# Reordered start (loads, masks, copies, rates, first batches' weights) and a last unit finished in two token halves, in a fused conditioning, routed-FFN, long-convolution and per-head FFN kernel

**Trace summary.** How to read it: one execution, slowest core, us unless ns; L and a number is a source line. 1 busy time by engine, 2 the same in 40 slices (tenths; PEclk the granted TensorE clock), 3 DMA queues, 4 the chain that set the end, 5 groups by cost and what they waited for, 6 DMA issues and landing times.

```text
span 184.3 us, 4191 instructions
## 1 busy us (share of the span) xinstructions
PE 161.8 (88%) x1649; PEld 86.2 (47%) x1660; DVE 125.8 (68%) x330; ACT 81.3 (44%) x118; POOL 74.5 (40%) x106
## 2 busy tenths in 40 slices
PE   7857798699999999999999999899989998989710
PEld 2413644236545445456338455899956442112100
DVE  4989699949758999696465724643576479888510
ACT  0496972625062632621463014200056548999800
POOL 3478782766120034200053007002778077873430
PEclk9999999889999999999999999999999999999985
DMA  3999998000156000660189999996899959999460
GB/s 95 260 335 323 396 370 185 6 14 0 34 198 229 5 0 23 208 231 4 14 247 345 353 380 359 351 383 214 260 294 370 401 161 309 370 329 363 183 274 2
DMA packets 32179, 40.90 MB, mean 222 GB/s; under 512 B 6592, under 2 KB 24160, under 8 KB 32160
## 3 DMA queue, kind: packets, MB, share of 16 engines
q1 hardware_dynamic: 27464, 27.55, 45.3%
q0 software_dynamic: 3968, 12.98, 19.7%
q10 hardware_dynamic: 728, 0.10, 0.3%
HBM read 27.96 MB, written 12.66 MB: 220 GB/s over the span
## 4 chain that ended last, share of the span: by engine, by line
PE 61%; DVE 10%; ACT 9%; issue 5%; DMA 5%; SPq 4%; ACTq 1%; POOL 1%; DVEq 0%
PE duo L1212 20%; PE duo L1370 11%; PE duo L1391 6%; PE duo L1221 6%; ACT hid L721 5%; DMA u_lo<-in_lora_b_t 5%; ACT hid L622 3%; PE duo L1187 3%; PE duo L1163 3%; PE duo L1402 3%; PE duo L1172 2%; PE duo L1151 2%; DVE c_lo L840 1%; PE duo L1197 1%; DVE tmask L1102 1%
## 5 line engine op out<-in xcount | busy, mean ns | idle before, releaser
L1212 PE MATMUL duo<-c_hi,wb 128*128 128x512 f16 x128 | 42.7, 389 | 0.8 <-issue 0.2
L721 ACT ACTIVATE hid<-duo 128x1024 f32<-128x1024 f32 x32 | 31.0, 1021 | 27.3 <-PE duo L1391 26.2
L553 POOL TENSOR_TENSOR u_lo<-u,u_hi 128x512 bf16<-128x512 f32 x15 | 17.3, 1170 | 57.2 <-ACT u_hi L648 57.2
L622 ACT ACTIVATE hid<-duo,bias_h 128x512 f32<-128x512 f32 x32 | 19.8, 691 | 17.1 <-PE duo L1151 17.1
L1212 PEld LDWEIGHTS duo<-c_hi,wb 128*128 128x128 f16 (+1 forms) x128 | 12.8, 100 | 17.3 <-issue 4.8
L1212 PE MATMUL duo<-c_lo,wb 128*128 128x512 bf16 x53 | 20.4, 384 | 0.0
L952 DVE SCALAR_TENSOR_TENSOR u<-duo,bb_col,u 128x512 f32<-128x512 f32 x16 | 11.4, 744 | 10.8 <-PE duo L1221 10.8
L1402 PE MATMUL duo<-hid,down_sb 128*32 128x512 f32 x128 | 17.0, 605 | 1.0 <-ACT hid L721 1.0
L648 ACT CAST u_hi<-u 128x512 f16<-128x512 f32 x16 | 9.7, 624 | 16.0 <-DVE u L952 15.8
L485 POOL DMA_INDIRECT w_raw<-in_w_sess,row_w x12 | 13.2, 1100 | 7.5 <-DVE row_w L759 4.5
L1391 PE MATMUL duo<-tmask,c_t 32*128 32x512 f16 (+1 forms) x192 | 13.2, 377 | 2.7 <-ACT hid L721 1.9
(11 more groups left out here) (209 smaller groups left out, 301.8 us busy)
## 6 DMA issues: line engine op xcount, KB each, us to landing
x_sb<-in_x SPq DMA_DIRECT2D x16, 256.0 KB, 7.8
u<-in_x_steps SPq DMA_DIRECT2D x4, 1024.0 KB, 7.8
x_rows<-u SPq DMA_DIRECT2D x8, 512.0 KB, 5.8
x_sb<-k_rev SPq DMA_DIRECT2D x16, 256.0 KB, 5.7
toep<-k_rev SPq DMA_DIRECT2D x8, 256.0 KB, 4.7
y_rows<-c_hi SPq DMA_DIRECT2D x4, 512.0 KB, 5.1
toep<-in_w_base_t SPq DMA_DIRECT2D x1, 1024.0 KB, 8.0
ph<-k_rev SPq DMA_DIRECT2D x4, 256.0 KB, 5.7
```

Of the source, the lines that this page charges most:

```text
L553: nc.gpsimd.tensor_tensor(u_lo[:, i, :, b], u[:, g % 2, i], u_hi[:, i, :, b], ALU.subtract).then_inc(s_ul, 1)
L622: nc.scalar.activation(hid0[:, (4 * m + r) % 8, :], cond_banks(m)[r][:, :], ACT.Gelu, bias=bias_h[:, 4 * m + r:4 * m + r + 1]).then_inc(s_ ...
L721: nc.scalar.activation(hid1[:, 2 * v % 8:2 * v % 8 + 2, :], ps_u(v)[:, :, :], ACT.Gelu).then_inc(s_ug, 1)
L1212: mm(acc[:, :], w[:, k, P * i:P * (i + 1)], c[:, g % 2, k, :], start=(k == 0 and w is wb_hi and c is c0_hi), stop=False, skip_group_check= ...
```

**Timings so far.**

| what | value |
|---|---|
| device time, median of 3 runs | 185.99 us (184.91 to 187.2) |
| the profiled execution's own time | 186.13 us |
| its span in the trace | 184.3 us |
| TensorE matmul busy | 161.8 us, 88% |
| VectorE busy | 125.8 us, 68% |
| ScalarE busy | 81.3 us, 44% |
| GpSimd busy | 74.5 us, 40% |
| mean granted TensorE clock | 0.975 of full speed |
| chain that ended last | PE 61%, DVE 10%, ACT 9%, issue 5%, DMA 5%, SP queue 4% |
| last GELU, ScalarE, 128x1024, mean | 1021 ns |
| half as wide a GELU, 128x512, mean | 691 ns |
| last addition (VectorE, 128x512) | 0.69 us, from 175.92 us |

**Computes.**

```python
# x: (64 batches, 32 channels, 512 steps), float32
def L0_cond(x, session_ids, channel_counts, seq_lens, W_sess, b_sess, W2, b2):
    xm = x * cmask[:, :, None]                       # channel < channel_counts
    h = gelu(einsum('bct,bch->bht', xm, W_sess[session_ids]) + b_sess[session_ids][:, :, None])
    return (einsum('bht,hs->bst', h, W2) + b2[None, :, None]) * tmask[:, None, :]   # step < seq_lens

def L0_ffn(x, W_base, b_base, W_router, A, B):       # x flattened to 2048 tokens of 512
    rw, sel = top_k(xf @ W_router.T, 2); rw = softmax(rw)
    w = einsum('tk,tke->te', rw, one_hot(sel, 8))
    lora = einsum('ter,te,eor->to', einsum('td,erd->ter', xf, A), w, B) * 2.0
    return xf @ W_base.T + b_base + lora

def L1_cond(u, length, log_dt, C, log_A_real, A_imag, D):
    dtA = (-exp(log_A_real) + 1j * A_imag) * exp(log_dt)[:, None]
    Cs = C * (exp(dtA) - 1) / A
    k = 2 * einsum('hn,hnl->hl', Cs, exp(dtA[:, :, None] * arange(512))).real
    return (causal_conv(mask(u), k) + mask(u) * D[:, None]) * mask

def L1_ffn(x, up, down, perm):                       # 16 heads of 32 features, hidden 128
    t = x[:, perm] per head; return unpermute(gelu(t @ up[h]) @ down[h])

x = x + L0_ffn(L0_cond(x, ...), ...)
x = x + L1_ffn(L1_cond(x, ...), ...)
```

**Change tried.** At the start: the mask lengths, router weights and base weights are loaded ahead of `a_im` and the x of groups 4 to 7, and `b_t` has a semaphore of its own. The one-hot weights of groups 0 and 1 are made and copied one group at a time; those of 2 and 3 come from a later `pick`. VectorE keeps only the range reduction of the exponential for the convolution's rates; its polynomial and the products go to GpSimd, between the gathers of groups 5 and 6. All four first step masks are written before the first `cond_masked`. The split of the weights moves behind the split of the first groups on both engines. `kernel_decays` moves from between `cond_masked` and `route_second` to behind `turned_lo`, `weights(6)` and `weights(7)` move to behind `route_second`, `kernel_factors` to behind the last base product of tile 0. ScalarE loads the GELU table right after the sines, and in tile 0 takes the `spread` tanh after the two copies. At the end, the last GELU, the last `falls` and the last addition are done in two halves of 256 tokens.

```diff
+        def pick_bank(n):
+            return bank[(5, 6, 7, 7)[n]]
+        def last_half(part):
+            return ps_o[(UNITS - 1 + part) % 2][:, 0:T // 2]
...
 @block.sync
-            sp.dma_start(kai[:, :], ...).then_inc(s_kai, 16)
-            sp.dma_start(seq_sb[:, :], ...).then_inc(s_seq, 16)
-            sp.dma_start(kc[0:C, :, :], c_ri).then_inc(s_kci, 16)
-            sp.dma_start(ar_t, ...).then_inc(s_ar, 16)
+            sp.dma_start(seq_sb[:, :], ...).then_inc(s_seq, 16)
+            sp.dma_start(ar_t, ...).then_inc(s_ar, 16)
+            sp.dma_start(wb_t, ...).then_inc(s_wb, 16)
+            sp.dma_start(kai[:, :], ...).then_inc(s_kai, 16)
             for i in range(GPT, 2 * GPT):
                 sp.dma_start(x_sb[:, i, :], xg[i]).then_inc(s_x[i], 16)
-            sp.dma_start(wb_t, ...).then_inc(s_wb, 16)
-            sp.dma_start(b_t, lora_b_t).then_inc(s_wb, 16)
+            sp.dma_start(b_t, lora_b_t).then_inc(s_bt, 16)
+            sp.dma_start(kc[0:C, :, :], c_ri).then_inc(s_kci, 16)
...
-            sp.wait_ge(s_wbl, 1)
+            sp.wait_ge(s_wbl, 2)
             load_toeplitz(0)
 @block.gpsimd
+            def kernel_rates():
+                pool.wait_ge(s_kx, 1)
+                frac, left = ks[:, 2, 0:NST + 1], ks[:, 1, 0:NST + 1]
+                for c in EXP_COEFFS[1:]:
+                    then(G.tensor_scalar(frac, frac, c, None, ALU.add))
+                    then(G.tensor_tensor(frac, frac, left, ALU.mult))
+                then(G.tensor_scalar(frac, frac, 1.0, None, ALU.add))
+                then(G.tensor_tensor(ke[:, :], frac, ksc[:, :].bitcast(F32), ALU.mult))
+                dt = ke[:, NST:NST + 1]
+                G.tensor_scalar(kre, ke[:, 0:NST], dt, stride_re[:, 0:1], ALU.mult, ALU.mult)
+                pool.wait_ge(s_kai, 16)
+                then(G.tensor_scalar(kim, kai[:, :], dt, stride_im[:, 0:1], ALU.mult, ALU.mult))
...
-            for i in range(4, 8):
+            for i in range(4, 6):
                 session_weights(i)
+            kernel_rates()
             kernel_phases()
+            for i in range(6, 8):
+                session_weights(i)
             kernel_poles()
...
-                    pool.wait_ge(s_oe, HQ * (2 * a + 1) + j + 1)
+                    pool.wait_ge(s_oe, HQ * (2 * a + 1) + j + 1 + (a == NA - 1 and j == HQ - 1))
 @block.scalar
+            for n in range(2):
+                cond_hi(n)
             act.wait_ge(s_ar, 16)
             nc.scalar.copy(ar_hi[:, :, :], ar_t).then_inc(s_wh, 1)
-            for n in range(2):
-                cond_hi(n)
-            act.wait_ge(s_wb, 32)
-            nc.scalar.copy(wb_hi[:, :, :], wb_t).then_inc(s_wh, 1)
-            for r in range(3):
-                gelu(2, r)
+            act.wait_ge(s_wb, 16)
+            nc.scalar.copy(wb_hi[:, 0:2, :], wb_t[:, 0:2]).then_inc(s_wh, 1)
             for n in range(2, 4):
                 cond_hi(n)
-            gelu(2, 3)
+            nc.scalar.copy(wb_hi[:, 2:4, :], wb_t[:, 2:4]).then_inc(s_wh, 1)
+            for r in range(4):
+                gelu(2, r)
+            act.wait_ge(s_bt, 16)
             nc.scalar.copy(b_hi[:, :], b_t).then_inc(s_wh, 1)
             kernel_turns()
+            nc.scalar.activation(tiny[:, :], bias_h[0:1, 0:1], ACT.Gelu)
...
-                    spread(g)
+                    if g == 1:
+                        spread(g)
                     for j in range(2):
                         cond_hi(2 * m + j)
+                    if g == 0:
+                        spread(g)
...
+                if v < 2 * UNITS - 1:
+                    nc.scalar.activation(...[whole]..., ACT.Gelu).then_inc(s_ug, 1)
+                    continue
+                for part in range(2):
+                    tok = slice(T // 2 * part, T // 2 * (part + 1))
+                    nc.scalar.activation(hid1[:, 2 * v % 8:2 * v % 8 + 2, tok], ps_u(v)[:, :, tok], ACT.Gelu).then_inc(s_ug, 1)
 @block.vector
-            for i in range(NA):
-                V.tensor_tensor(pick[:, 2 * i:2 * i + 2]...).then_inc(s_pick, 1)
+            picked(0, 1)
+            picked(1, 2)
             V.tensor_scalar(row_w[:, :], ...).then_inc(s_row, 1)
...
-            picked_weights(0)
+            for n in range(2):
+                picked_weights(n).then_inc(s_wa, 1)
+            picked(2, 4)
+            V.tensor_scalar(quad_hot[:, :], ...)
+            V.tensor_scalar(cmask[:, :], ...).then_inc(s_cm, 1)
             V.tensor_copy(bias_h[:, :], ...).then_inc(s_bh, 1)
-            kernel_rates()
+            exp_range(...)
+            for n in range(2, 4):
+                picked_weights(n).then_inc(s_wm, 1)
...
-            for n in range(2):
+            for n in range(4):
                 steps_mask(n)
             cond_masked(0)
             cond_masked(1)
-            V.tensor_tensor(ar_lo ...).then_inc(s_wl, 1)
             for n in range(4, 6):
                 weights(n)
             cond_lo(0)
-            cond_lo(1)
-            for n in range(2, 4):
-                steps_mask(n)
             cond_masked(2)
             cond_masked(3)
-            V.tensor_tensor(wb_lo[:, 0:2, :], ...).then_inc(s_wbl, 1)
+            cond_lo(1)
+            V.tensor_tensor(ar_lo ...).then_inc(s_wl, 1)
             cond_lo(2)
             cond_lo(3)
-            V.tensor_tensor(wb_lo[:, 2:4, :], ...).then_inc(s_wbl, 1)
-            for n in range(6, 8):
-                weights(n)
-            V.tensor_tensor(b_lo ...).then_inc(s_wl, 1)
+            for i in range(2):
+                V.tensor_tensor(wb_lo[:, 2 * i:2 * i + 2, :], ...).then_inc(s_wbl, 1)
...
                 for j in range(2):
                     cond_masked(2 * m + j)
-                if g == 0:
-                    kernel_decays()
                 route_second(g)
+                if g == 0:
+                    for n in range(6, 8):
+                        weights(n)
                 for j in range(2):
                     cond_lo(2 * m + j)
                 route_weights(g)
                 if g == 0:
                     for n in range(6, 8):
                         steps_mask(n)
+                    V.tensor_tensor(b_lo ...).then_inc(s_wl, 1)
...
                 turned_lo(g)
+                if g == 0:
+                    kernel_decays()
...
-            heads_out(UNITS - 1)
+            for part in range(2):
+                dve.wait_ge(s_od, UNITS + part)
+                v = ...[256 of the 512 tokens]...
+                V.tensor_tensor(v, last_half(part)..., v, ALU.add).then_inc(s_oe, 1)
 @block.tensor
             second(1)
+            turned(1)
             first(2)
-            turned(1)
             low_rank(0, 0)
...
                     turned(m + 1)
-                    if g == 0:
-                        kernel_factors()
...
                 linear_base(g, 3, (1, 2, 3))
+                if g == 0:
+                    kernel_factors()
                 linear_lora(g, 3)
...
-            falls(UNITS - 1)
+            for part in range(2):
+                pe.wait_ge(s_ug, 2 * UNITS + part)
+                pe.wait_ge(s_oe, UNITS - 2 + part)
+                for i in range(4):
+                    last = mm(last_half(part)[DH * i:DH * (i + 1), :], down_sb[:, NH - 4 + i, :],
+                              hid1[:, (4 * (UNITS - 1) + i) % 8, T // 2 * part:T // 2 * (part + 1)], start=True, stop=True)
+                last.then_inc(s_od, 1)
```

More of the change, by code:

```diff
@@ L258, in adaln_ffn_kernel @@
         s_wb = sem("s_wb")
+        s_bt = sem("s_bt")
         s_ar = sem("s_ar")
@@ L298, in adaln_ffn_kernel @@
         s_ka = sem("s_ka")
-        s_kra = sem("s_kra")
+        s_kx = sem("s_kx")
         s_kpo = sem("s_kpo")
@@ L392, in _ @@
                 sp.dma_start(x_sb[:, i, :], xg[i]).then_inc(s_x[i], 16)
+            sp.dma_start(seq_sb[:, :], seq_len.rearrange("(one b) -> one b", one=1).broadcast_to([P, B])).then_inc(s_seq, 16)
+            sp.dma_start(ar_t, low_router_t.rearrange("(k p) n -> p k n", p=P)).then_inc(s_ar, 16)
+            sp.dma_start(wb_t, w_base_t.rearrange("(k p) o -> p k o", p=P)).then_inc(s_wb, 16)
             sp.dma_start(kai[:, :], bass.AP(tensor=a_im.tensor, offset=0, ap=[[0, 2], [NST, C], [1, NST]])).then_inc(s_kai, 16)
-            sp.dma_start(seq_sb[:, :], seq_len.rearrange("(one b) -> one b", one=1).broadcast_to([P, B])).then_inc(s_seq, 16)
-            sp.dma_start(kc[0:C, :, :], c_ri).then_inc(s_kci, 16)
-            sp.dma_start(ar_t, low_router_t.rearrange("(k p) n -> p k n", p=P)).then_inc(s_ar, 16)
             for i in range(GPT, 2 * GPT):
                 sp.dma_start(x_sb[:, i, :], xg[i]).then_inc(s_x[i], 16)
-            sp.dma_start(wb_t, w_base_t.rearrange("(k p) o -> p k o", p=P)).then_inc(s_wb, 16)
-            sp.dma_start(b_t, lora_b_t).then_inc(s_wb, 16)
+            sp.dma_start(b_t, lora_b_t).then_inc(s_bt, 16)
+            sp.dma_start(kc[0:C, :, :], c_ri).then_inc(s_kci, 16)
             sp.dma_start(bb_col[:, :], b_base_c).then_inc(s_bb, 16)
@@ L498, in _ @@
```

(87 more changed lines are left out.)

**Effect.** The changed kernel takes 189.12 us (median of 6 runs, 188.56 to 190.22) beside 185.89 us for the kernel before: 1.02 times as long, 95% interval 1.0163 to 1.0238. The prediction was 182.4 us. Its profiled execution took 188.56 us, with a span of 186.8 us and a mean granted TensorE clock of 0.951, where the kernel before had 184.3 us and 0.975. Medians in this document are over all executions; ratios and intervals leave out those few that ran in a slower state.

A forecast was written before the change was run, and what follows sets the result against it. Bound: VectorE's chain until tile 0's transposed routing weights reach TensorE at 34.91 us, then TensorE. Head 4.9 us less 1.3 and 0.5 gives 3.1; end 0.5; 185.99 - 3.1 - 0.5 = 182.4 us, 8 in 10 between 180.9 and 184.9.

The forecast's parts named there:

- the 3.6 us that were forecast: Whole kernel: 3.1 us saved at the head and 0.5 us at the end, from 185.99 to 182.4 us.
- the first masked copies can start about 1 us earlier: VectorE's start: with most of the exponential removed, copies at 13.04 us start about 1 us earlier despite two more masks.
- the wait for the base weights: VectorE, before the low-rank product's second half: arrival and cast wait removed, worth some 2.9 us with the earlier masked copies.
- The decays leave the path, 2.0 us: VectorE before tile 0's transposed routing weights reach TensorE: removing the decays, 28.52 to 30.47 us, saves 2.0 us.
- Then the gains end just when TensorE comes to the factors; 0.5 us for that and unseen waits: GpSimd's gains, started after the moved decays, end near 42 us as TensorE reaches the factors; 0.5 us given back.
- GpSimd's longer chain holds up the gathers of groups 6 and 7 by 1.3 us: GpSimd's 16 more steps: last gather lands about 27.7 us, where VectorE could be at 26.5; 1.3 us given back.
- The end in two halves, 0.5 us: Kernel end: halved matmuls and addition save about 0.9 us, GELU in two pieces costs 0.3 us; 0.5 us net.
- The gain should last: After the head: everything later, stores and gathers too, is released by TensorE's progress, so the head's 3.1 us should last.
- The strongest way to the other side: Slow GpSimd rates delay gathers, then gains by 4 us or more; TensorE idles, clock falls, 187.5 us; over-2% loss chance 0.03.

**Why the prediction was wrong.**

**The main cause.** The changed kernel is 2.0% slower (1.63 to 2.38%) because small loads that its start waits for land late, and because TensorE then waits for GpSimd at the factors (the small transposes that bring the convolution kernel's gains, which GpSimd computes from VectorE's decays, into place). The bias b2, 0.5 KB, issued at 3.6 us in both kernels, holds back the first GELU to 13.09 us, where it had started at 8.79 us. With the mask lengths and the large loads made to wait until the small ones had landed, the GELU started at 8.70 us and the kernel took 185.79 instead of 189.12 us: 3.3 us. With the decays of the convolution kernel moved up as well, so that GpSimd is ready when TensorE asks for the factors, it took 183.57 us: 2.2 us more, 5.6 us in all. That is 1.2% (0.4 to 2.0%) less than the kernel before, or 2.3 us of the 3.6 us that were forecast.

**The step that failed first: that the first masked copies can start about 1 us earlier, a part of the 2.9 us that the prediction gave this and the wait for the base weights together.** The sum took every load to land as before, only sooner where it was issued sooner. The base weights were issued 3.3 us earlier, and the first masked copy started 4.6 us later (17.68 instead of 13.04 us), because the first GELU did. What was left out is that moving some loads changes when others land. In the kernel before, ScalarE's queue with the small loads moved its last packets between 8 and 9 us; in the changed kernel it moved 10 of the same 728 between 13 and 14 us. Between 6 and 8 us it moved 339 packets before the change, 103 after it, and 355 with the large loads held back. Even in that last kernel, with the GELU on time, the first masked copy was 1.4 us late (14.48 us) and not 1 us early, as its mask lengths were now issued late and VectorE waited 2.3 us for them. The new order of loads alone, put into the kernel before, cost 1.6% (1.0 to 2.2%); there VectorE waited for `a_im`, the imaginary part of the rates, until 15.53 us.

How the large loads hold up the small ones is not shown. The Trainium skill, "DMA: Bandwidth & Descriptors", section "Queues, rings and completion order", says that each DMA engine goes round the queues that have work, a packet at a time. Engines kept full by large packets do not account for the traces: between 6 and 8 us the share of the queue with the large loads fell too, from 85.3 to 71.7%, beside that of the small queue, from 11.0 to 3.2%.

**The wait itself.** The GELU that b2 held up does not read b2. ScalarE's program waits for it there, in both kernels, and only VectorE's masked copies read it. Leaving this wait out was not tried. It would give back part of the delay at most: W2, which TensorE's next product reads, was issued at 4.2 us or later and one of its two loads took 9.1 us to land, so an estimate is that this product could start at 13.3 us at the earliest instead of at 15.57.

**Not settled.** The new order of loads, put into the kernel before, delayed the first GELU to 10.64 us and so is enough to delay the small ones, but not the only way: with the old order put back in the changed kernel they still held the first GELU until 11.31 us, and the kernel took 188.46 us. GpSimd's first gather, 0.4 us earlier after the change, is not the reason, as with it moved back to 6.92 us the GELU, in the one execution there is, started at 11.91 us. What else in the first 6 us of the changed kernel delays them was not found.

**"The decays leave the path, 2.0 us" was right, and too small.** With the decays alone put back ahead of the second routing step, TensorE's product with W2 for pair 3 (counted from 0) came at 44.39 instead of 40.38 us, 4.0 us later. That is most of why the changed kernel was level with the one before at 40.4 us in spite of a GELU 4.3 us late.

**"Then the gains end just when TensorE comes to the factors; 0.5 us for that and unseen waits" was the second failure.** That the two would meet was foreseen; the size was not. GpSimd ended its gains at 47.62 us, when TensorE had been ready since 46.33. It is not only the late start: with the small loads on time the gains ended at 44.63 us and TensorE still waited 1.28 us. In the changed kernel TensorE waited 1.35 us for the matmuls of the factors, and after it the granted clock was 0.72 over the stretch from 47 to 53 us, where it had been 1.00. From the product with W2 of pair 3 to that of pair 4 it took 16.02 instead of 13.01 us, 3.0 us, and 13.01 us again both with the decays back and with them moved up. A wait that ends a dense stretch was priced by its length, and it cost over twice that. The Trainium skill, "TensorE: Matmul & The Clock Gate", section "What's actually happening", states that the array has a clock of 1.2 GHz when it has been little used and of 2.4 GHz when it has been busy; the rows agree, with 128x512 matmuls that start 0.40 to 0.43 us apart behind the wait and 0.22 us apart before it.

**"GpSimd's longer chain holds up the gathers of groups 6 and 7 by 1.3 us" held, where it could be seen.** Rates and phases were put at 10.7 us and took 11.0 us (12.26 to 23.28 us), though the phase steps, taken as 0.5 us at most, have that as their mean and one took 0.89 us. In the changed kernel the wait could not be seen, as VectorE came to their weights only at 33.38 us. In the kernel with both waits gone it is there, 1.10 us on VectorE:

```profile
29.98 0.26 DVE L839 TENSOR_SCALAR w_raw<-w_raw,cmask 128x64 f32<-128x64 f32 x1 [1.10 <-DMA w_raw<-in_w_sess,row_w]
```

**The end in two halves, 0.5 us,** held: the last scatter follows the one before it by 1.40 instead of 2.04 us, 0.64 us.

**"The gain should last" failed in part.** The loss did last: the 3.0 us that TensorE was behind at its product of pair 4 were 2.5 us in the span (186.8 against 184.3 us), the end's saving taken off. The gain did not: with both waits gone the product of pair 4 came 3.3 us earlier than before the change (50.07 instead of 53.40 us), the last product with W2 2.8 us (90.81 instead of 93.59 us), and the last scatter but one 1.9 us (172.92 instead of 174.85 us). Where the 1.4 us went was not traced, and they are about what that kernel lacks of the forecast.

**The strongest way to the other side** was named as GpSimd being slower at the rates, with TensorE idle at the factors, a lower clock and 187.5 us, and the chance of a loss over 2% was put at 0.03. TensorE's wait and the lower clock came, but not by that way: GpSimd took about the time that was given it, began the rates late (12.26 us) because VectorE's first step on them waited 2.7 us for their inputs, and began the gains late because VectorE's decays had been moved behind the routing weights.

**What to carry to other kernels.**

Before a large load is moved ahead, list the small loads in flight beside it on any queue, who waits for them, and whether that engine reads them at all; a wait that shows no idle time before the change may have no slack. The same goes for the cure: holding a queue back also holds back what else is in it. Price an idle gap of TensorE by the time to the next fixed point in the trace, with the clock behind the gap, and not by the gap. Where the start of a chain is moved behind other work, put its new end and its consumer on one time axis before calling the chain hidden.

**What was not expected of the hardware.**

- A load of 0.5 KB issued at 3.6 us held back ScalarE until 13.09 us in the changed kernel, and until 13.08 and 13.46 us in those with only the decays moved back or forward, whose start is the same: the delay is large, and repeats. Meanwhile the DMA engines were not full: SyncE's queue had 49.7% of their time between 7 and 8 us and 32.2% between 8 and 9 us.
- A small VectorE multiplication, 128x64, that takes 0.26 us elsewhere took 2.5 us in the changed kernel and 2.9 us in the one with both waits taken out, each time until GpSimd's run of subtractions ended. In the latter:

```profile
45.26 3.38 POOL L577 TENSOR_TENSOR u_lo<-u,u_hi 128x512 bf16<-128x512 f32 x3
45.83 2.91 DVE L925 TENSOR_TENSOR tables<-tables 128x64 f32<-128x64 f32 x1
49.23 0.26 DVE L925 TENSOR_TENSOR tables<-tables 128x64 f32<-128x64 f32 x1
```

  The Trainium skill, "GPSIMD Engine Reference", section "1. Specifications", says that GpSimd's SBUF interfaces are shared with VectorE, with contention where a VectorE instruction has two SBUF inputs. This multiplication has two, and the trace agrees.
